# A graph layer with mixing and experts on one core: two bias rows taken out of TensorE's sums in the last pass

**Profile.** How to read it: one execution, slowest core, us unless ns; L and a number is a source line. 1 busy time by engine, 2 the same in 40 slices (tenths; PEclk the granted TensorE clock), 3 DMA queues, 4 the chain that set the end, 5 groups by cost and what they waited for, 6 DMA issues and landing times. The chain is left out here.

```text
span 2732.8 us, 46805 instructions
## 1 busy us (share of the span) xinstructions
PE 2533.7 (93%) x13418; PEld 2132.2 (78%) x13418; DVE 1675.4 (61%) x3948; ACT 1063.1 (39%) x2080; POOL 1212.8 (44%) x1584
## 2 busy tenths in 40 slices
PE   6999999999999999959699977999894999999997
PEld 5888888888888888848588865788683788888886
DVE  4554554555545545436455555555563999999997
ACT  2223233232232332324344433444343665556653
POOL 2444334343343433417222245222275666666662
PEclk9999999999999999979899988999997999999999
DMA  5222221122212232146677755777666444444441
GB/s 142 61 60 82 83 75 60 60 75 90 75 60 60 63 100 69 53 105 119 160 239 238 242 147 96 236 243 235 193 122 132 121 134 140 125 142 128 143 129 53
DMA packets 147023, 334.17 MB, mean 122 GB/s; under 512 B 61816, under 2 KB 61880, under 8 KB 144192
## 3 DMA queue, kind: packets, MB, share of 16 engines
q1 hardware_dynamic: 107264, 302.24, 36.5%
q0 software_dynamic: 39680, 31.02, 6.5%
HBM read 153.69 MB, written 179.25 MB: 122 GB/s over the span
## 5 line engine op out<-in xcount | busy, mean ns | idle before, releaser
L558 DVE SCALAR_TENSOR_TENSOR a_ztl<-a_ring,a_zb,a_zth 128x500 fp32r<-128x500 f32 x160 | 116.4, 737 | 347.9 <-ACT a_zth L471 347.9
L87 PE MATMUL l_pp<-w_self_h,l_hth 128*125 128x512 f32 x640 | 266.6, 417 | 0.5 <-DVE l_htl L870 0.5
L89 PE MATMUL a_ring<-a_xth,a_w_lo 128*128 128x500 f32 x640 | 254.4, 397 | 0.0
L89 PE MATMUL l_pp<-w_self_h,l_htl 128*125 128x512 f32 x640 | 253.9, 397 | 0.0
L87 PE MATMUL a_ring<-a_xth,a_w_hi 128*128 128x500 f32 x640 | 249.5, 390 | 4.2 <-issue 4.2
L88 PE MATMUL l_pp<-w_self_l,l_hth 128*125 128x512 f32 x640 | 253.1, 396 | 0.0
L88 PE MATMUL a_ring<-a_xtl,a_w_hi 128*128 128x500 f32 x640 | 249.2, 389 | 0.0
L875 DVE TENSOR_TENSOR l_pout<-l_pp,bias 125x512 f32<-125x512 f32 x160 | 110.7, 692 | 213.1 <-PE l_pp L89 213.1
L493 ACT ACTIVATE a_gz<-a_ring 125x256 f32<-125x256 f32 x320 | 122.5, 383 | 302.7 <-PE a_ring L89 302.5
L887 ACT ACTIVATE l_h<-l_pin,l_rnorm 125x512 f32<-125x512 f32 x160 | 115.7, 723 | 264.2 <-POOL l_rnorm L850 264.2
L848 POOL TENSOR_SCALAR l_floor<-l_ss 125x1 f32<-125x1 f32 x160 | 37.6, 235 | 394.7 <-DVE l_junk L862 394.7
(11 more groups left out here) (234 smaller groups left out, 7567.8 us busy)
## 6 DMA issues: line engine op xcount, KB each, us to landing
l_pin<-kept_p SPq DMA_DIRECT2D x80, 448.0 KB
kept_h<-l_h SPq DMA_DIRECT2D x80, 448.0 KB
kept_p<-l_pout SPq DMA_DIRECT2D x80, 448.0 KB
a_x<-in_x SPq DMA_DIRECT2D x20, 896.0 KB
kept_h<-a_xn SPq DMA_DIRECT2D x40, 448.0 KB
kept_p<-a_pout SPq DMA_DIRECT2D x40, 448.0 KB
kept_phi_q<-a_phq SPq DMA_DIRECT2D x40, 448.0 KB
d_pin<-kept_p SPq DMA_DIRECT2D x40, 448.0 KB
```

The source lines that it names most:

```text
L87: pe.matmul(out, a_hi, b_hi, start=first, stop=False)
L89: return pe.matmul(out, a_lo, b_hi, start=False, stop=last)
L558: dve.scalar_tensor_tensor(zt[1][:, m, :], ring[m][:, 0:GT], zb[:, i, m:m + 1], zt[0][:, m, :].bitcast(F32), ALU.add, ALU.subtract).then_i ...
```

**Starting point.**

- time, median of 3: 2735.55 us (2734.63 to 2736.48)
- the profiled execution: 2734.78 us, its span 2732.8 us
- busy: PE, DVE, POOL, ACT: 93%, 61%, 44%, 39% of the span
- DMA over the span: 122 GB/s
- pass a: from 0 to about 1,070 us
- pass d: from about 2,070 us to the end

**Task.**

```python
xn = layernorm(x)
g = xn                                     # three graph layers
for l in range(3):
    neigh = segment_sum(g[src], dst) / deg
    g = relu(g @ W_self[l] + neigh @ W_neigh[l] + b[l]);  g = g / norm(g)
# linear attention over 8 heads of 64, phi = fourth-power sketch
out = (phi_q @ (phi_k.T @ v)) / (phi_q @ phi_k.sum() + 1e-6)
x = x + g + (out @ Wp + bp)
y = layernorm(x)                           # (x - mean) * rstd
gate = softmax(y @ Wg);  scores = top-2 of gate, renormalised
for e in range(8):                         # W1[e] 512x32, W2[e] 32x512
    x = x + (gelu(y @ W1[e] + b1[e]) @ W2[e] + b2[e]) * scores[:, e]
```

**Patch.** In the first pass, each group's 500 rows of x are copied from DRAM to a DRAM tensor xb, and GpSimd's queue then issues a transfer from the SBUF row bp, broadcast over the group's rows, that adds to what lies in xb. Pass d loads xb in place of x, and the matmul of `one` by bp is gone. For the hidden product, the column mean of W1 and Wg is subtracted from the weights and b1/512 added, and the layer norm's shift gives y + 1 in place of y; then (y + 1) @ W' holds y @ W1 + b1, and the matmul of `one` by b1 is gone too. The column sums come from four fp32 matmuls by a matrix of ones, once, at step 0 of pass d.

```diff
@@ -316,7 +316,12 @@
+            def copy_rows(g):
+                need(sp, xb_copied, 16 * g)
+                sp.dma_start(k.xb[bass.ds(g * GT, GT), :], arg["x"][bass.ds(g * GT, GT), :]).then_inc(xb_copied, 16)
+
             def body(g):
+                copy_rows(g)
                 sp.wait_ge(xn_done, J * (g + 1))
...
@@ -365,6 +371,12 @@
+                if isinstance(g, int) and g == 0:
+                    pool.wait_ge(rows_in, 64)
+                pool.wait_ge(xb_copied, 16 * (g + 1))
+                alone(pool, w.pool_waited)
+                pool.dma_start(k.xb.rearrange("(q j) d -> q j d", j=J)[bass.ds(g * PT, PT), :, :],
+                               k.bp[0:PT, :].unsqueeze(1).broadcast_to([PT, J, D]), accum_op=ALU.add).then_inc(xb_added, 16)
...
@@ -1111,12 +1123,12 @@
-                load_pair(sp, xin, arg["x"], 0, 2 * i, x_in[i])
+                load_pair(sp, xin, k.xb, 0, 2 * i, x_in[i])
+            sp.wait_ge(zeroed, 3)
...
-            sp.dma_start(b1_raw[0:2 * S, 0:FE], arg["L0_ffn_b1"].rearrange("(o e) f -> o (e f)", o=1).partition_broadcast(2 * S)).then_inc(w_in, 16)
+            sp.dma_start(b1_raw[:, 0:FE], arg["L0_ffn_b1"].rearrange("(o e) f -> o (e f)", o=1).partition_broadcast(P)).then_inc(w_in, 16)
...
-                    load_pair(sp, xin, arg["x"], group(n, jn) + 1, jn - 1, x_in[jn // 2])
+                    load_pair(sp, xin, k.xb, group(n, jn) + 1, jn - 1, x_in[jn // 2])
...
@@ -1147,18 +1159,14 @@
-            pool.memset(one_raw[:, :], 0.0).then_inc(zeroed, 1)
...
-            for i in range(2):
-                pool.memset(one_raw[i * S:i * S + 1, :], 1.0).then_inc(one_set, 1)
-            pool.wait_ge(one_set, 2)
...
-                    pool.tensor_scalar(shift[:, r:r + 1], product[:, :], -1.0, None, ALU.mult).then_inc(shift_done, 1)
+                    pool.tensor_scalar(shift[:, r:r + 1], product[:, :], -1.0, 1.0, ALU.mult, ALU.add).then_inc(shift_done, 1)
...
@@ -1213,22 +1221,19 @@
-                if isinstance(s, int) and s == 0:
-                    pe.wait_ge(w_lo, 1)
...
-                    pe.matmul(b_mix[j % 2][0:PT, :], one[:, :], bp[:, :], start=True, stop=False)
                     for c in range(C):
                         part = slice(c * PT, (c + 1) * PT)
-                        mm = three(pe, b_mix[j % 2][0:PT, :], qt[0][:, j % 2, part], qt[1][:, j % 2, part], m_hi[:, c, :], m_lo[:, c, :], False, c == C - 1)
...
+                if isinstance(s, int) and s == 0:
+                    pe.wait_ge(w_in, 16 * (NE + 2))
+                    for c in range(C):
+                        mm = pe.matmul(b_w1[:, 0:FG], k.ones[:, :], w1_raw[:, c, :], start=c == 0, stop=c == C - 1)
+                    mm.then_inc(w_sum, 1)
                 if isinstance(s, int) and s == 2:
-                    pe.wait_ge(w_lo, 3)
+                    pe.wait_ge(w_lo, 1)
                 n = s - 2
                 if ok(n):
 
                     pe.wait_ge(ty_lo, n + 1)
 
                     need(pe, gelu_done, n)
-                    pe.matmul(b_w1[0:PT, 0:FG], one[:, :], b1[:, :], start=True, stop=False)
                     for c in range(C):
                         part = slice(c * PT, (c + 1) * PT)
-                        mm = three(pe, b_w1[0:PT, 0:FG], yt[0][:, j % 2, part], yt[1][:, j % 2, part], w1[0][:, c, :], w1[1][:, c, :], False, c == C - 1)
+                        mm = three(pe, b_w1[0:PT, 0:FG], yt[0][:, j % 2, part], yt[1][:, j % 2, part], w1[0][:, c, :], w1[1][:, c, :], c == 0, c == C - 1)
                     mm.then_inc(hid_full, 1)
...
         @block.scalar
         def _(act):
-            act.activation(bp[:, :], k.bp[:, :], ACT.Copy).then_inc(w_hi, 1)
             act.wait_ge(eps_set, 1)
-            act.wait_ge(one_set, 2)
-            act.activation(one[:, :], one_raw[:, :], ACT.Copy).then_inc(w_hi, 1)
 
             def hidden_weights():
-                act.wait_ge(w_in, 16 * (NE + 2))
-                act.activation(b1[:, :], b1_raw[:, :], ACT.Copy).then_inc(w_hi, 1)
+                act.wait_ge(w_centred, 2)
                 act.activation(w1[0][:, :, :], w1_raw[:, :, :], ACT.Copy).then_inc(w_hi, 1)
...
         @block.vector
         def _(dve):
-            dve.wait_ge(w_hi, 2)
-            dve.tensor_tensor(bp[S:2 * S, :], k.bp[S:2 * S, :], bp[S:2 * S, :].bitcast(F32), ALU.subtract).then_inc(w_lo, 1)
...
             def hidden_weights():
-                dve.wait_ge(w_hi, 4)
-                dve.tensor_tensor(b1[S:2 * S, :], b1_raw[S:2 * S, :], b1[S:2 * S, :].bitcast(F32), ALU.subtract).then_inc(w_lo, 1)
+                dve.wait_ge(w_sum, 1)
+                dve.tensor_tensor(b1_raw[:, :], b1_raw[:, :], b_w1[:, 0:FG], ALU.subtract).then_inc(w_centred, 1)
+                dve.wait_ge(w_centred, 1)
+                dve.scalar_tensor_tensor(w1_raw[:, :, :], b1_raw[:, :].unsqueeze(1).broadcast_to([P, C, FG]), 1.0 / D, w1_raw[:, :, :],
+                                         ALU.mult, ALU.add).then_inc(w_centred, 1)
+                dve.wait_ge(w_hi, 1)
                 dve.tensor_tensor(w1[1][:, :, :], w1_raw[:, :, :], w1[0][:, :, :].bitcast(F32), ALU.subtract).then_inc(w_lo, 1)
...
+    k.xb = dram("xb", [N, D])
```

More of the change, by code:

```diff
@@ L250, in build_pass_a @@
             "gz_done", "half_done", "phi_done", "ph_hi", "ph_lo", "kacc_done", "acc_done", "p1_done"))
-        xn_out = w.sem("xn_out")
+        xn_out, xb_copied, xb_added = w.sem("xn_out"), w.sem("xb_copied"), w.sem("xb_added")
         p_out = [w.sem(f"p_out{i}") for i in range(2)]
@@ L339, in _ @@
             sp.wait_ge(xn_out, 64 * G)
+            sp.wait_ge(xb_copied, 16 * G)
             for i in range(2):
@@ L386, in _ @@
             pool.wait_ge(scattered, 32 * G)
+            pool.wait_ge(xb_added, 16 * G)
         @block.tensor
@@ L1054, in build_pass_d @@
         w2, w2_lo = w.sb("w2", [P, HC + 1, D], F32R), w.sb("w2_lo", [P, HC, D], F32R)
-        b1_raw, b1 = w.sb("b1_raw", [P, FG]), w.sb("b1", [P, FG], F32R)
-        bp = w.sb("bp", [P, D], F32R)
-        one_raw, one = w.sb("one_raw", [P, PT]), w.sb("one", [P, PT], F32R)
+        b1_raw = w.sb("b1_raw", [P, FG])
         expert = w.sb("expert", [PT, NE])
@@ L1083, in build_pass_d @@
         b_mix, b_w2 = ([w.ps(f"{n}{i}") for i in range(2)] for n in ("b_mix", "b_w2"))
-        one_set, w2_in = w.sem("one_set"), w.sem("w2_in")
+        w2_in = w.sem("w2_in")
         product_done, eps_set, eps_done = w.sem("product_done"), w.sem("eps_set"), w.sem("eps_done")
         eps = w.sb("eps", [PT, 1])
-        zeroed, expert_set, w_in, w_hi, w_lo, expert_done = (w.sem(n) for n in ("zeroed", "expert_set", "w_in", "w_hi", "w_lo", "expert_done"))
+        zeroed, expert_set, w_in, w_sum, w_centred, w_hi, w_lo, expert_done = (w.sem(n) for n in (
+            "zeroed", "expert_set", "w_in", "w_sum", "w_centred", "w_hi", "w_lo", "expert_done"))
         p_in, q_in, x_in, o_out = ([w.sem(f"{n}{i}") for i in range(2)] for n in ("p_in", "q_in", "x_in", "o_out"))
@@ L1113, in _ @@
                 load_pair(sp, qin, k.phi_q, 0, 2 * i, q_in[i])
-                load_pair(sp, xin, arg["x"], 0, 2 * i, x_in[i])
-            sp.wait_ge(zeroed, 4)
+                load_pair(sp, xin, k.xb, 0, 2 * i, x_in[i])
+            sp.wait_ge(zeroed, 3)
             sp.dma_start(w1_raw[:, :, FE:FG], arg["L0_ffn_Wg"].rearrange("(c p) e -> p c e", p=P)).then_inc(w_in, 16)
@@ L1155, in _ @@
             pool.iota(expert_i[:, :], pattern=[[1, NE]], base=0, channel_multiplier=0).then_inc(expert_set, 1)
-            pool.wait_ge(zeroed, 4)
+            pool.wait_ge(zeroed, 3)
             pool.wait_ge(eps_set, 1)
             pool.wait_ge(expert_set, 1)
-            for i in range(2):
-                pool.memset(one_raw[i * S:i * S + 1, :], 1.0).then_inc(one_set, 1)
-            pool.wait_ge(one_set, 2)
             def body(s, j):
@@ L1221, in body @@
                     need(pe, x2_done, s - 1)
-                    pe.matmul(b_mix[j % 2][0:PT, :], one[:, :], bp[:, :], start=True, stop=False)
                     for c in range(C):
                         part = slice(c * PT, (c + 1) * PT)
-                        mm = three(pe, b_mix[j % 2][0:PT, :], qt[0][:, j % 2, part], qt[1][:, j % 2, part], m_hi[:, c, :], m_lo[:, c, :], False, c == C - 1)
+                        mm = three(pe, b_mix[j % 2][0:PT, :], qt[0][:, j % 2, part], qt[1][:, j % 2, part], m_hi[:, c, :], m_lo[:, c, :], c == 0, c == C - 1)
                     mm.then_inc(mix_full, 1)
@@ L1230, in body @@
                     if isinstance(s, int) and s == U:
-                        pe.wait_ge(w_lo, 5)
+                        pe.wait_ge(w_lo, 3)
                     pe.wait_ge(ts_lo, 2 * (n + 1))
@@ L1356, in hidden_weights @@
             def hidden_weights():
-                dve.wait_ge(w_hi, 4)
-                dve.tensor_tensor(b1[S:2 * S, :], b1_raw[S:2 * S, :], b1[S:2 * S, :].bitcast(F32), ALU.subtract).then_inc(w_lo, 1)
+                dve.wait_ge(w_sum, 1)
[4 more added lines that the diff above has]
```

(3 more changed lines are left out.)

**Estimate beforehand.** It took TensorE to bound the last pass's steady part, VectorE close behind. 17 us saved there, less 5 for pass d's start and 2 for the first pass, gave about 10 us faster: 2725 us, range 2709 to 2746.

**After the run.** The kernel needs nearly the same time, 0.26% more.

The changed kernel took 2741.27 us (median of 10 runs, 2739.57 to 2743.88) against 2734.02 us before (10 runs, 2728.59 to 2738.82). The ratio is 1.0026 with a 95% interval of 1.0018 to 1.0035: a small but real loss of 7 us, where 10 us of gain had been forecast. Its profiled execution had a span of 2739.7 us.

A forecast was written before the change was run, and what follows sets the result against it.

The forecast's parts named there:

- 10 us of gain: Whole kernel: 17 us saved in the last pass less 5 and 2 us of charges, about 10 us faster, 2725 us.
- The prediction's reading of the limit: Last pass, steady part: bound by TensorE, busy 296.2 of 300 us, with VectorE close behind at 285.7 us.
- the 0.21 us saved on each of 80 tiles, 17 us: Last pass: a tile goes from 7.59 to about 7.38 us without its two bias matmuls; TensorE alone would give 28 us.
- a VectorE "floor" of 7.23: Last pass: VectorE's busy time of 7.23 us a tile, taken as its floor, level with TensorE after losing 0.36 us.
- an allowance of 0.15 us: Last pass: small waits left with both engines level at 7.23 us, giving about 7.38 us a tile.
- charged with 5 us for the chain of column sums, centring and splitting: Pass d's start, end of step 0: VectorE stands still for a serial chain including four fp32 matmuls, 5 us lost.
- charged with 1 to 2 us: First pass: the copy delays the statistics some 4 us, just absorbed by slack; 1 to 2 us lost, mostly first group.
- the steady groups would absorb the copy and the transfer: First pass: the copy's delay of some 4 us absorbed by slack, the transfer's issue free before a 9.25 us hole.
- The 5 us assumed for GpSimd's issue: First pass: issuing a 500-row transfer per group takes GpSimd 5 us, estimated from 1.30 us for 125 indirect rows.
- The named way to the slower side: First pass: slow copy or transfer holds TensorE 1.5 us per group, 30 us lost, 2753 us; slower by over 0.2%: 0.22.

**Why the prediction was wrong.**

**The main cause.** The last pass is paced by VectorE, and the change lengthened VectorE's time in it. To make y + 1, GpSimd's 125x1 shift operation became a multiply and add, which takes 0.19 us where the plain multiply took 0.24. GpSimd's addition xh (125x512) therefore starts 0.05 us before VectorE's small comparison is_second instead of level with it, and is_second stands for 1.31 us instead of 0.18 in 17 of the 20 tiles that have it, one tile in four; 0.5 us comes back at gap_low, a small operation of VectorE behind it whose own wait for GpSimd is gone. The kernel before with nothing but this operation changed took 2743.7 us, a ratio of 1.0033, and the changed kernel with nothing but this operation put back, which leaves b1 out, took 2731.3 us, 0.9989. So the operation costs 9 to 10 us. That it is order and not form was shown by the whole change with two idle memsets on GpSimd before xh: 2731.0 us, 1.0001, with xh 0.01 us behind is_second.

**The prediction's reading of the limit** was that TensorE, busy 296.2 of 300 us, bounds the last pass, and VectorE with 285.7 comes close behind. This was wrong. VectorE spent the rest in gaps of at most 0.24 us before its own operations and waited for TensorE for 1.4 us only. With a quarter of a microsecond of VectorE's work taken from every tile and all matmuls kept, the kernel before fell by 16 us (0.9936), and TensorE then did its unchanged work at 7.45 us a tile, down from about 7.6. TensorE's busy time before, 7.50 us a tile, was thus not what held the pass, close as it came.

**The step that failed in the sum** was the 0.21 us saved on each of 80 tiles, 17 us. It came from 7.59 us less a VectorE "floor" of 7.23, its busy time, plus an allowance of 0.15 us. The busy time leaves out the gaps and holds waits for GpSimd (VectorE's multiplication qn, 125x512, stood for 1.5 to 1.8 us instead of 0.69 in 36 of 80 tiles), and the pass has unequal steps: where the gate's operations fall, two steps out of four take 8.83 and 8.1 us with the two bias matmuls and without them. Fewer matmuls shortened only two of eight steps, from 6.92 and 6.79 to 6.58 us. With the shift operation put back the mean went from 7.64 to 7.57 us, so the removed matmuls are worth 0.07 us a tile, 5 to 6 us in 80 tiles, not 17.

**The start of the last pass** had been charged with 5 us for the chain of column sums, centring and splitting. From the first load's issue to the first result took 79.2 us before and 77.6 us after (78.5 and 78.4 in the two kernels with only the shift operation flipped); the charge was wrong. TensorE stands idle for 4.06 us in front of the first transposes of y, where it was 5.10.

**The first pass** had been charged with 1 to 2 us. Made alone it cost about 4 us (1.0014, 1.0004 to 1.0024), and 4.1 us by the mean start of the last pass in three profiles with the old and seven with the new first pass, 2.9 of it in the first group; that the steady groups would absorb the copy and the transfer was right. The 5 us assumed for GpSimd's issue were 2.3.

**What the sum left out** was a term as large as the whole forecast, and it turned the sign. GpSimd's changed operation, 9 to 10 us, was not in the prediction at all, so it stood at nothing. The named way to the slower side, a first pass that holds TensorE by 1.5 us in every group, did not happen either: a group took 57.43 us in both. That the 2741 us lie within the stated 2709 to 2746 is luck, since what took the time there was not named.

**The sum as measured**, from the profiles: the last pass from its first load to the end took 657.2 us before and 668.0 us with the new shift operation alone, 10.8 more. The changed kernel took 660.8 us for it and 649.5 with the old operation, so all else of the change saved 657.2 - 649.5 = 7.7 us there. With 4.1 us of the first pass that is 10.8 - 7.7 + 4.1 = 7.2 us, against 7 measured. The 7.7 us stand against the 17 - 5 = 12 of the prediction. The parts agree to a microsecond or two; single executions of the kernel before spread over 10 us, so the split is no finer than that.

**What to carry to other kernels.**

The higher busy share did not tell which engine sets the pace. List the waits of the second-busiest engine too; when it waits for nobody, suspect it, and take a little of its work away to see whether the time falls. Its floor is its whole cycle with the gaps, step by step. Where VectorE and GpSimd both work from SBUF, compare the longest duration of each small operation with its shortest; here a factor of seven was a wait that no list showed, and 0.05 us on GpSimd turned it on or off. Putting the engine that has slack behind on purpose gained more than taking two matmuls out of every tile: with six idle memsets, 0.24 us together, the changed kernel took 2714.3 us (0.9933), 17 us less than with two, where the matmuls were worth 5 to 8.

**What the runs showed of the hardware that was not expected.**

- On GpSimd, a 125x1 tensor_scalar with a multiply and an add took 0.191 us (median of 80), with the multiply alone 0.240 us (median of 80). Why the form with more to do is shorter, no run shows.
- Some 0.01 us of start decided who waits, about as fine as the trace tells starts apart: with one memset, xh 0.01 to 0.02 us ahead of is_second made it take 1.34 us in 16 tiles and let it through once, and in the kernel before, level or 0.01 us ahead, it let it through every time at 0.18 us. The 32-column is_second waited 1.13 us and the 512-column qn 1.10 us, each about until GpSimd's operation had ended.
- The accumulating transfer of 1000 KB from SBUF to DRAM took 23.0 us from issue to landing, the plain copy of the same rows from DRAM to DRAM 6.5 us; GpSimd was busy for 2.3 us with issuing the first.
